# The middle of a three-part macaron block: clears moved, the two norms taken from one variance, work moved to ScalarE, and a scan with other pieces, masks and scaled rows

## The chip, the cores and the metric

One Trainium2 chip, 8 cores, one sequence of 256 tokens by 128 features on each; the cores do the same work on other data and don't talk to each other. A time is the device time of one execution in microseconds, that of the slowest core.

## The reference, cut to what matters

Each core computes a first stack of six attention and feed-forward layers, then a memory layer (the middle), then a stack of six again. The change lies in the middle:

```python
x = x + 0.5 * ffn_stack(layernorm(x))
x = x + memory(layernorm(x))               # the middle
x = x + 0.5 * ffn_stack(layernorm(x))

def memory(x, norm_weight, Wk, Wv, Wq, eta, Wout):
    x_norm = x * rsqrt(mean(x * x) + EPS_RMS) * norm_weight
    k, q = elu(x_norm @ Wk.T) + 1, elu(x_norm @ Wq.T) + 1      # 64 wide
    v = x_norm @ Wv.T                                          # 128 wide
    M = 0                                                      # 64 x 128
    for t in range(256):
        surprise = norm(v[t] - k[t] @ M)
        M = M + eta[:, None] * surprise * outer(k[t], v[t])
        M = (M - mean(M)) * rsqrt(var(M) + EPS_LN)             # over the whole of M
    return x + (q @ M) @ Wout.T
```

## The kernel before, in words

The five engines run programs of their own and meet at counters (semaphores). Activations are kept transposed, features on the partitions and tokens on the columns. The stacks work on half sequences in slots; the last slots of the first stack have no projection left, so GpSimd's last work there is `scale_scores` (L1372) of stream 11.

The **start of the middle** is a chain over all engines (`mid_start_pe`, `mid_start_act`, `mid_start_dve`, and the head of `scan_pool`). It makes the layer norm, the second norm, k, v and q, then sums over the features as products with a matrix of ones (sums of k, of e = eta k, of v, of v squared, and of products of neighbouring k and e). From them the scan's coefficients go into wide tables in SBUF: `terms` (258 rows of 40), `fac` (272 rows of 20), `carry` (257 of 4) and `w_rows` (33 of 40). Most of their places are constants, which GpSimd fills with memsets (L641 to L647) once the first stack is done. `masked` holds products of the rows `gram` with a pattern `own`. `keep_clock` issues spare products on TensorE. Counters `md_pe`, `md_act`, `md_dve` count the steps by hand-written numbers.

The **scan** (`scan_dve`, `scan_pe`, `scan_act`, `scan_pool`) never forms M in the loop: it carries ten numbers `res` from token to token. At each step t, in this order on VectorE: `res` (L528), the update of the answers held in `fac` ("bulk", L499), `cap` (L499, which waits for a root of ScalarE, L626), `carry` (L488, which waits for TensorE's coefficient product of `terms`, L605) and `poly` (L495). ScalarE turns `cap` into a row of `w_rows` (L633) for the next `res`; GpSimd makes the next row of `terms` (L712).

Steps come in 16 chunks of 16; c is the chunk and o the step in it. For a chunk TensorE makes products of `masked` in **pieces** (L571), which land in one bank for its first 8 steps and in another for its last 8. A finished chunk is **folded** into M in three turns: TensorE turns its weights (L583), VectorE scales rows with them (`e_scaled`, L507), TensorE makes the change of M (L588), VectorE adds it to `m`, TensorE makes answers from it (L592), VectorE adds them to `fac` (L516). The constants of order:

```python
FOLD_AT, FOLD_SEEN = (3, 6, 9), (3, 6, 8)
PIECE, PIECES = STEPS // 4, 4
PIECE_AT = (1, 10, 12, 14)
```

At a chunk's end GpSimd rescales by a factor f (VectorE, L553, at o = 13): `new_units` (L674, L678), a border row of `terms` (L718), held answers (L684), a weight row (L690).

Of the kernel before, what the change touches and what calls it, by code (L numbers as in the profile page):

```python
# [9 lines left out]
AX = mybir.AxisListType  # L10
# [40 lines left out]
def tables():  # L51
# [29 lines left out]
    bias[:, 2] = EPS_RMS  # L81
# [20 lines left out]
def build(nc, xT, w_qkv, w_o, w_1, w_2, smalls, scales, mem_w, consts, out, stacks=STACKS):  # L102
    ctx = ExitStack()
    with ctx:
# [92 lines left out]
        def mid_buffers():  # L197
            alloc = ExitStack()

            def sb(name, shape):  # L200
                return alloc.enter_context(nc.sbuf_tensor(name, shape, F32))
            return dict(
                yn=sb("yn", [128, SEQ]), msq=sb("msq", [128, SEQ]), mlog=sb("mlog", [128, SEQ]), mrs=sb("mrs", [128, 2, SEQ]),
                neg=sb("neg", [64, 2, SEQ]), qT=sb("qT", [64, SEQ]), vT=sb("vT", [128, SEQ]), mem_T=sb("mem_T", [128, SEQ]),
                eta=sb("eta", [64, 1]), ke=sb("ke", [64, PAIRS_HELD, 2]), e32=sb("e32", [64, NCH, ROWS]), va=sb("va", [128, NCH, ROWS]),
# [3 lines left out]
                gram=sb("gram", [128, NCH // TILE_CHUNKS, 2 * ROWS]), own=sb("own", [128, STEPS]),  # L209
                masked=sb("masked", [128, 2, STEPS, 2 * ROWS]), e_scaled=sb("e_scaled", [128, MEM]),  # L210
                fac=sb("fac", [128, PAIRS_HELD, FACTORS]), terms=sb("terms", [128, SEQ + 2, ROW]),
                carry=sb("carry", [128, SEQ + 1, 2, 2]), poly=sb("poly", [128, 2, ROW]), res=sb("res", [128, 4, RESULTS]), w_rows=sb("w_rows", [128, 2 * STEPS + 1, ROW]),
# [61 lines left out]
        CLEARS, ZEROS, Z_READY, STARTS, STARTS_POOL = 9, 9, 33, 45, 5  # L274

        FOLD_AT, FOLD_SEEN = (3, 6, 9), (3, 6, 8)
        PIECE, PIECES = STEPS // 4, 4
        PIECE_AT = (1, 10, 12, 14)
# [19 lines left out]
        def mid_start_pe(pe):  # L298
# [3 lines left out]
            pe.wait_ge(md_dve, 3)  # L302
            pe.matmul(bank_m[:, 0:SEQ], mean_w, skip[:, :], start=True, stop=True).then_inc(md_pe, 1)
            keep_clock(pe, 8, SPARE_MID)
            pe.wait_ge(md_act, 1)
            pe.matmul(bank_m[:, SEQ:2 * SEQ], mean_w, g.msq[:, :], start=True, stop=True).then_inc(md_pe, 1)
            keep_clock(pe, 16, SPARE_MID)
            pe.wait_ge(md_act, 4)
            pe.matmul(bank_t[:, 0:SEQ], mean_w, g.msq[:, :], start=True, stop=True).then_inc(md_pe, 1)
            keep_clock(pe, 14, SPARE_MID)  # L310
            pe.wait_ge(md_dve, 6)
            pe.matmul(bank_p[0][0:MEM, 0:SEQ], wk_T, g.yn[:, :], start=True, stop=True).then_inc(md_pe, 1)
            pe.matmul(bank_s[0][:, 0:SEQ], wv_T, g.yn[:, :], start=True, stop=True).then_inc(md_pe, 1)
# [12 lines left out]
            pe.wait_ge(md_dve, 13)
            pe.wait_ge(md_act, 10)
            pe.matmul(bank_s[0][:, 0:SEQ], g.ones[0:MEM, :], g.kk2[:, :], start=True, stop=True)
            pe.matmul(bank_s[0][:, SEQ:2 * SEQ], g.ones[0:MEM, :], g.ee2[:, :], start=True, stop=True).then_inc(md_pe, 1)

            pe.wait_ge(md_act, 11)
            for n in range(NCH // TILE_CHUNKS):
                last = pe.transpose(bank_t[:, MEM * n:MEM * (n + 1)],
                                    g.e32[:, TILE_CHUNKS * n:TILE_CHUNKS * (n + 1), :].rearrange("p c r -> p (c r)"), ident[0:MEM, 0:MEM])
# [8 lines left out]
            pe.wait_ge(md_act, 10)  # L343
            pe.wait_ge(md_dve, 17)
# [5 lines left out]
        def mid_start_act(act):  # L350
            act.wait_ge(md_dve, 4)
            act.activation(g.msq[:, :], x[:, :], ACT.Square).then_inc(md_act, 1)
            act.wait_ge(md_pe, 2)
            act.activation(g.mlog[:, :], bank_m[:, SEQ:2 * SEQ], ACT.Ln, bias=eps).then_inc(md_act, 1)
            act.wait_ge(md_act, 2)
            act.activation(g.mrs[:, 0, :], g.mlog[:, :], ACT.Exp, scale=-0.5).then_inc(md_act, 1)
            act.wait_ge(md_dve, 5)
            act.activation(g.msq[:, :], x[:, :], ACT.Square).then_inc(md_act, 1)
            act.wait_ge(md_pe, 3)
            act.wait_ge(md_act, 3)  # L360
            act.activation(g.mlog[:, :], bank_t[:, 0:SEQ], ACT.Ln, bias=eps_rms).then_inc(md_act, 1)
            act.wait_ge(md_act, 5)
            act.activation(g.mrs[:, 1, :], g.mlog[:, :], ACT.Exp, scale=-0.5).then_inc(md_act, 1)
            act.wait_ge(md_dve, 7)
# [1084 lines left out]
```

## Time and profile before

| | us |
|---|---|
| time, median of 3 runs | 897.32 |
| the runs | 895.70, 897.32, 911.14 |
| the profiled execution's own time | 896.37 |
| its span, slowest core (4) | 894.6 |
| spans of the other cores | 885.4 to 891.5 |

Of the span, TensorE's products are busy 84%, VectorE 77%, ScalarE 55%, GpSimd 38%; these are means over stages that differ. The granted TensorE clock is full in most of both stacks and half of it (1.2 GHz) in the scan. On core 4, whose rows stand below, the first stack ends at 284.4 us, the scan's first coefficient product starts at 320.46 and the scan ends at 614.2. In the rows, PE is TensorE, PEld its weight load, DVE VectorE, ACT ScalarE, POOL GpSimd; L605 is line 605 of the kernel.

### The profile page before, as it was taken

The page shows a single profiled execution, that of the slowest core. Times are in us where ns is not written, and L with a number is a line of the kernel's source. Part 1 is how long each engine was busy: PE and PEld are TensorE (multiplying, and loading weights), DVE is VectorE, ACT ScalarE, POOL GpSimd, SP SyncE. Part 2 cuts the span into 40 slices and gives each one's busy share as a digit, 9 for nine tenths or more (in the row PEclk, how much of TensorE's full clock was granted, in tenths as well). Part 3 has the DMA queues.
Part 4 walks back from the last instruction along what each step waited for, and adds up shares of the span by engine and source line. Part 5 has one row for each costly group of instructions (what it writes and reads, how often), then busy time and mean ns, then how long its engine had stood idle before and what let it go on. Part 6 is the DMA issues. An engine that isn't in the chain of part 4 may idle for free.

```text
span 894.6 us, 24675 instructions; the slowest of 8 cores (885.4 to 894.6 us)
## 1 busy us (share of the span) xinstructions
PE 749.0 (84%) x9226; PEld 521.7 (58%) x9226; DVE 684.6 (77%) x2343; ACT 493.2 (55%) x1209; POOL 341.5 (38%) x592
## 2 busy tenths in 40 slices
PE   4799999898988668878877888877699998899997
PEld 1466666566667445556655655554366666566666
DVE  3688778788872888788888888785588888777784
ACT  2467777676763224444444444443466766667774
POOL 1454544444442633232223222220444445444440
PEclk9799999999999755555555555555899999999999
DMA  8424262526360000000000000000325362525230
GB/s 246 113 47 132 52 179 52 169 56 161 79 184 2 1 0 1 1 1 0 1 0 1 1 1 1 1 1 0 100 68 139 83 179 53 173 47 176 55 100 8
DMA packets 41855, 59.59 MB, mean 67 GB/s; under 512 B 8588, under 2 KB 27016, under 8 KB 40200
## 3 DMA queue, kind: packets, MB, share of 16 engines
q1 hardware_dynamic: 41736, 58.01, 23.7%
q8 instruction: 73, 1.20, 0.6%
q14 instruction: 46, 0.38, 0.2%
HBM read 34.26 MB, written 0.13 MB: 38 GB/s over the span
## 4 chain that ended last, share of the span: by engine, by line
DVE 27%; issue 17%; PE 10%; POOL 10%; ACT 5%; POOLq 0%; DVEq 0%
DVE poly L495 5%; PE bank_o L605 4%; DVE cap L499 4%; DVE res L528 3%; ACT root L626 3%; POOL turned L1378 3%; POOL diff L1372 3%; DVE bank_o L488 2%; PE bank_s L571 2%; PE bank_p L571 2%; DVE prod L1217 1%; DVE prod L1213 1%; DVE ssq L1225 1%; DVE fac L499 1%; DVE ke L418 1%
## 5 line engine op out<-in xcount | busy, mean ns | idle before, releaser
L605 PE MATMUL bank_o<-terms,ones 128*128 128x40 f32 x512 | 162.6, 424 | 58.8 <-POOL terms L712 43.6
L605 PEld LDWEIGHTS bank_o<-terms,ones 128*128 128x128 f32 x512 | 127.2, 312 | 113.5 <-POOL terms L712 82.2
L864 PE MATMUL bank_p<-wqkv,xs 128*128 128x512 f32 x288 | 152.0, 639 | 19.2 <-DVE prod L1217 8.8
L1378 POOL TENSOR_TENSOR turned<-prod 128x512 f32<-128x512 f32 x96 | 120.2, 1272 | 90.5 <-DVE prod L1217 90.5
L712 POOL TENSOR_TENSOR terms<-fac 128x20 f32<-128x20 f32 x254 | 56.4, 222 | 192.7 <-DVE fac L499 191.6
L633 ACT ACTIVATE w_rows<-cap,res 128x20 f32<-128x20 f32 x256 | 80.0, 313 | 83.3 <-DVE cap L499 74.0
L626 ACT ACTIVATE root<-res 128x1 f32<-128x1 f32 x256 | 51.9, 203 | 88.1 <-DVE res L528 88.1
L1372 POOL TENSOR_TENSOR diff<-diff,rnorm 128x512 f32<-128x512 f32 x48 | 50.0, 1042 | 117.2 <-DVE diff L1245 117.2
L864 PEld LDWEIGHTS bank_p<-wqkv,xs 128*128 128x128 f32 x288 | 48.2, 194 | 76.6 <-DVE prod L1217 37.2
L1384 POOL TENSOR_TENSOR turned<-turned,rnorm 128x512 f32<-128x512 f32 x48 | 50.0, 1043 | 76.3 <-ACT rnorm L1075 76.0
L1067 ACT ACTIVATE sq<-bank_p 128x512 f32<-128x512 f32 x96 | 57.3, 597 | 35.8 <-PE bank_p L864 19.8
L499 DVE SCALAR_TENSOR_TENSOR cap<-res,root 128x1 f32<-128x1 f32 x255 | 56.4, 221 | 23.2 <-ACT root L626 0.3
L1213 DVE TENSOR_TENSOR prod<-bank_p,rots 128x512 f32<-128x512 f32 x96 | 65.9, 687 | 6.3 <-ACT sq L1067 5.4
L879 PE MATMUL bank_p<-const,turned 128*128 128x128 f32 x384 | 59.2, 278 | 12.9 <-DVE prod L1217 7.5
L495 DVE TENSOR_TENSOR_SCAN poly<-w_rows,bank_o 128x40 f32<-128x40 f32 x256 | 60.5, 236 | 8.8
L1217 DVE TENSOR_TENSOR prod<-bank_p,rots 128x512 f32<-128x512 f32 x96 | 65.5, 682 | 0.0
L1225 DVE TENSOR_REDUCE ssq<-sq 128x8 f32<-128x512 f32 x96 | 61.0, 678 | 0.0
L879 PEld LDWEIGHTS bank_p<-const,turned 128*128 128x128 f32 x384 | 44.0, 142 | 20.6 <-DVE prod L1217 14.8
L488 DVE TENSOR_TENSOR bank_o<-res,carry 128x4 f32<-128x4 f32 x256 | 42.4, 166 | 12.4 <-PE bank_o L605 10.7
L528 DVE TENSOR_TENSOR_SCAN res<-w_rows,poly 128x10 f32<-128x10 f32 x256 | 46.0, 180 | 7.6
L1236 DVE TENSOR_REDUCE smax<-bank_s 128x4 f32<-128x256 f32 x96 | 36.3, 420 | 18.3 <-PE bank_s L896 16.5
L926 PEld LDWEIGHTS bank_o<-v,probT 64*32 64x32 f32 x3072 | 34.3, 106 | 26.6 <-issue 26.6
(229 smaller groups left out, 1426.1 us busy)
## 6 DMA issues: line engine op xcount, KB each, us to landing
v<-v_rows SPq DMA_DIRECT2D x360, 64.0 KB
wqkv<-in_w_qkv SPq DMA_DIRECT2D x12, 1536.0 KB, 9.6
wo<-in_w_o SPq DMA_DIRECT2D x12, 512.0 KB, 5.8
w<-in_w SPq DMA_DIRECT2D x12, 341.0 KB
scale_in<-in_scales SPq DMA_DIRECT2D x12, 128.0 KB, 5.2
w<-in_w SPq DMA_DIRECT2D x12, 128.0 KB
const<-in_consts SPq DMA_DIRECT2D x1, 706.0 KB, 6.6
w<-in_w SPq DMA_DIRECT2D x12, 42.5 KB
```

Of the source, the lines that this page charges most:

```text
L495: dve.tensor_tensor_scan(g.poly[:, t % 2, :], w_row, bank_o[t % 2][:, 0:ROW], 0.0, ALU.mult, ALU.add).then_inc(scan_ready, 1)
L499: return dve.scalar_tensor_tensor(out=out, in0=in0, scalar=scalar, in1=in1, op0=op0, op1=op1)
L528: dve.tensor_tensor_scan(now, w_row[:, 0:RESULTS], g.poly[:, t % 2, SLOTS - 1:ROW:SLOTS], 0.0, ALU.mult, ALU.add).then_inc(scanned, 1)
L605: pe.matmul(bank_o[t % 2][:, 0:ROW], g.ones[:, :], g.terms[:, t, :], start=True, stop=True).then_inc(coef_full, 1)
L626: act.activation(g.root[:, t % 4:t % 4 + 1], now[:, TAU_AT:TAU_AT + 1], ACT.Sqrt).then_inc(root_done, 1)
L633: act.activation(g.w_rows[:, t % (2 * STEPS), :].rearrange("p (a b) -> p a b", b=SLOTS)[:, :, 1:3], g.cap[:, 0:1].unsqueeze(2).to_broadcas ...
L864: pe.matmul(bank_p[i % 2][:, :], xs[:, HALF * j:HALF * j + HALF], wqkv[:, p, at:at + GROUP], start=True, stop=True).then_inc(proj_full, 1)
L879: last = pe.transpose(bank_p[n % 2][:, 128 * c:128 * c + 128], turned[:, n, 128 * c:128 * c + 128], ident)
L1213: dve.tensor_tensor(prod[:, n % 2, 0, :].rearrange("p (h d) -> p h d", d=HEAD_DIM), bank, c_table, ALU.mult).then_inc(prod_done, 1)
L1217: dve.tensor_tensor(prod[:, n % 2, 1, :].rearrange("p (h r d) -> p h r d", h=GROUP_HEADS, r=2), swapped, s_table, ALU.mult)\
L1372: pool.tensor_tensor(d, d, rnorm[:, s % 2, u, 0, :].unsqueeze(2).to_broadcast([128, GROUP_HEADS, 64]), ALU.mult).then_inc(scaled_done, 1)
L1378: pool.tensor_tensor(turned[:, n, :], prod[:, n % 2, 0, :], prod[:, n % 2, 1, :], ALU.add).then_inc(turned_done, 1)
```

## The change

Nothing in the stacks' own work changes. The parts:

- **Clears.** `fac`, `carry` and `w_rows` are filled by `zero_held`, behind the last `scale_scores` of the first stack (`fac` in four quarters), in memory laid over buffers of the stack that are no longer read there; the buffers q and k of the stack change places for that. Of `terms` only the places that nothing else writes are cleared, with strides, in the old place. `own` is reduced at the kernel's very start.
- **Norms.** One centring product gives x minus its mean in PSUM; one variance gives both scales, by two logarithms and two exponentials.
- **Work of VectorE to ScalarE.** e = eta k, copies into `carry`, `fac` and `va`, squares, and multiples by constants. VectorE's steps at the start go from 45 to 32. The steps are counted by name.
- **Scan.** Five pieces in place of four, (first step, steps) as listed; the first three at o = 10, 12, 14 of the chunk before, the last two at o = 0 and 8 of the chunk itself. Folds at o = 2, 4, 6, on VectorE between bulk and `cap` instead of behind `poly`. `e_scaled` is made for all 128 partitions and not for the 32 of the chunk. f at o = 11. `masked` in eighths and not quarters, at o = 1, 5, 7, 9 of two chunks.

```diff
-            step(dve.tensor_tensor(x[:, :], skip[:, :], bank_m[:, 0:SEQ], ALU.subtract))
...
-            step(stt(g.yn[:, :], x[:, :], norm_w, g.mrs[:, 1, :], ALU.mult, ALU.mult))
...
+            stt(g.yn[:, :], centred, norm_w, g.mrs[:, 1, :], ALU.mult, ALU.mult)
+            need_act("scale")
+            tt(x[:, :], centred, g.mrs[:, 0, :], ALU.mult)
+            need_pe("k")
+            dve.tensor_scalar(g.neg[:, 0, :], bank_p[0][0:MEM, 0:SEQ], 0.0, None, ALU.min).then_inc(md_dve, 1)
...
-            need(step(dve.tensor_scalar(g.ke[:, 1:SEQ + 1, 1], g.ke[:, 0:SEQ, 0], g.eta[:, :], None, ALU.mult)))
...
+            act.wait_ge(md_dve, MD_DVE["k"])
+            act.activation(g.ke[:, 1:SEQ + 1, 1], g.ke[:, 0:SEQ, 0], ACT.Copy, scale=eta[:, :]).then_inc(md_act, 1)
...
+        def zero_held(pool):
+
+            quarter = PAIRS_HELD // 4
+            for n in range(4):
+                pool.memset(g.fac[:, quarter * n:quarter * (n + 1), :], 0.0).then_inc(zeroed, 1)
...
+            for buffer in (g.terms[:, 0:4, :], g.terms[:, SEQ:, :], g.terms[:, 4:SEQ, 0:ROW:8], g.terms[:, 4:SEQ, 4:ROW:8],
+                           g.terms[:, 4:SEQ, 11:30:2]):
+                pool.memset(buffer, 0.0).then_inc(zeroed, 1)
...
-        PIECE_AT = (1, 10, 12, 14)
...
+        FOLD_AT, FACTOR_AT = (2, 4, 6), STEPS - 5
+        PIECES = ((0, 3), (3, 3), (6, 2), (8, 4), (12, 4))
+        PIECE_AT = (10, 12, 14)
...
-                    dve.tensor_tensor(g.e_scaled[rows, :], g.e_rows[rows, n, :], bank_t[rows, 0:MEM], ALU.mult).then_inc(er_done, 1)
+                    dve.tensor_tensor(g.e_scaled[:, :], g.e_rows[:, n, :], bank_t[:, 0:MEM], ALU.mult).then_inc(er_done, 1)
...
+                if c >= 1 and o in FOLD_AT:
+                    if o == FOLD_AT[2]:
+                        dve.wait_ge(bulk_done, t)
+                    fold(c)[FOLD_AT.index(o)]()
...
+                if c < NCH - 1 and o in PIECE_AT:
                     piece(c + 1, PIECE_AT.index(o))
+                if 1 <= c < NCH and o in (0, 8):
+                    piece(c, 3 + o // 8)
...
+                        if a == STREAMS - 1:
+                            zero_held(pool)
```

TensorE at the border from chunk 0 to chunk 1; `bank_o0` and `bank_o1` take the coefficient products of even and odd steps, and the rows of `masked` are pieces. Before:

```order
L571 MATMUL bank_s1<-masked,va_rows 128x4x34
L605 MATMUL bank_o1<-terms,ones 128x40
L605 MATMUL bank_o0<-terms,ones 128x40
L605 MATMUL bank_o1<-terms,ones 128x40
L571 MATMUL bank_p0<-masked,va_rows 128x4x58
L605 MATMUL bank_o0<-terms,ones 128x40
L605 MATMUL bank_o1<-terms,ones 128x40
L583 MATMUL bank_t<-const,wc 32x64
```

And now:

```order
L607 MATMUL bank_s0<-masked,va_rows 128x2x46
L641 MATMUL bank_o1<-terms,ones 128x40
L641 MATMUL bank_o0<-terms,ones 128x40
L607 MATMUL bank_s1<-masked,va_rows 128x4x42
L641 MATMUL bank_o1<-terms,ones 128x40
L641 MATMUL bank_o0<-terms,ones 128x40
L619 MATMUL bank_t<-const,wc 32x64
```

The piece of 4 x 58 columns for the next chunk, which stood behind the product of o = 1, is gone; a piece of 4 x 42 columns of the same chunk stands behind the product of o = 0, and the weights are turned one step earlier.

VectorE in chunk 2, at the first turn of the fold. Before (o = 2 to 4):

```order
L528 SCALAR_TENSOR_TENSOR res<-w_rows,poly 128x10
L499 SCALAR_TENSOR_TENSOR fac<-bank_p,w_rows,fac 128x27x2
L499 SCALAR_TENSOR_TENSOR cap<-res,root 128x1
L488 TENSOR_TENSOR bank_o<-res,carry 128x2x2
L495 SCALAR_TENSOR_TENSOR poly<-w_rows,bank_o 128x40
L507 TENSOR_TENSOR e_scaled<-e_rows,bank_t 32x64
```

And now (o = 2):

```order
L557 SCALAR_TENSOR_TENSOR res<-w_rows,poly 128x10
L529 SCALAR_TENSOR_TENSOR fac<-bank_p,w_rows,fac 128x28x2
L537 TENSOR_TENSOR e_scaled<-e_rows,bank_t 128x64
L529 SCALAR_TENSOR_TENSOR cap<-res,root 128x1
L518 TENSOR_TENSOR bank_o<-res,carry 128x2x2
L525 SCALAR_TENSOR_TENSOR poly<-w_rows,bank_o 128x40
```

`e_scaled` now stands ahead of `cap` and covers all partitions; `m` (o = 4), the answers (o = 6) and f (o = 11) stand in the same place.

## Rows read from the trace of the kernel before

**Rows 1.** Busy time by stretch, the scan: start:end, length, engines' busy time, PE clock.

```profile
320.46:614.20 293.74, 236.52 (x726) 172.54 (x726) 239.31 (x1337) 131.66 (x511) 81.89 (x356) 0.50 0.00 1
```

**Rows 2.** Chain that ended last, start of the middle: start, length, what.

```profile
284.47 0.37 DVE own L401
...
286.27 0.43 DVE x L407
...
287.93 0.48 ACT mlog L354
...
288.88 0.44 DVE x L410
...
291.58 0.49 DVE yn L396
...
293.70 0.43 DVE ke L396
...
294.16 8.39 DVE ke L418
...
306.45 0.33 DVE na L439
306.78 0.52 DVE carry L440
...
313.33 0.64 DVE t L466
...
316.31 1.21 DVE terms L470
...
320.46 0.65 PE bank_o L605 x2
```

**Rows 3.** Instructions of line 647, GpSimd's memsets: ns least/median/most, starts, shapes.

```profile
L647 POOL MEMSET w_rows<- x4: 746/768/800, 291.2 to 293.0; 128x330 f32 x4
...
L647 POOL MEMSET terms<- x1: 8811/8811/8811, 293.6 to 293.6; 128x10320 f32 x1
```

**Rows 4.** Instructions in order of time, border of chunks 5 and 6 (t = 96 to 100).

```profile
429.39 0.65 PE L605 MATMUL bank_o<-terms,ones 128*128 128x40 f32 x2 [0.56 <-POOL terms L718]
...
430.38 0.65 PE L605 MATMUL bank_o<-terms,ones 128*128 128x40 f32 x2 [0.34 <-POOL terms L712]
...
431.15 0.17 DVE L488 TENSOR_TENSOR bank_o<-res,carry 128x4 f32<-128x4 f32 x1
...
431.25 1.11 PE L571 MATMUL bank_s<-masked,va_rows 32*128 32x232 f32 x2 [0.22 <-DVE fac L499]
...
431.62 0.18 DVE L528 TENSOR_TENSOR_SCAN res<-w_rows,poly 128x10 f32<-128x10 f32 x1
...
432.29 1.07 PE L605 MATMUL bank_o<-terms,ones 128*128 128x40 f32 x4
...
432.98 0.17 DVE L488 TENSOR_TENSOR bank_o<-res,carry 128x4 f32<-128x4 f32 x1 [0.68 <-PE bank_o L605]
...
433.45 0.18 DVE L528 TENSOR_TENSOR_SCAN res<-w_rows,poly 128x10 f32<-128x10 f32 x1
...
434.51 0.18 DVE L528 TENSOR_TENSOR_SCAN res<-w_rows,poly 128x10 f32<-128x10 f32 x1
434.61 0.26 DVE L499 SCALAR_TENSOR_TENSOR fac<-bank_p,w_rows,fac 128x54 f32<-128x54 f32 x1
...
434.96 0.23 DVE L499 SCALAR_TENSOR_TENSOR cap<-res,root 128x1 f32<-128x1 f32 x1
...
435.57 0.21 DVE L507 TENSOR_TENSOR e_scaled<-e_rows,bank_t 32x64 f32<-32x64 f32 x1
435.81 0.18 DVE L528 TENSOR_TENSOR_SCAN res<-w_rows,poly 128x10 f32<-128x10 f32 x1
```

**Rows 5.** Instructions in order of time, a piece of 168 columns in chunk 5.

```profile
425.18 0.93 PE L571 MATMUL bank_p<-masked,va_rows 32*128 32x168 f32 x2
...
426.04 0.65 PE L605 MATMUL bank_o<-terms,ones 128*128 128x40 f32 x2
```

More of the change, by code:

```diff
@@ L208, in mid_buffers @@
                 e_rows=sb("e_rows", [128, NCH // TILE_CHUNKS, MEM]), va_rows=sb("va_rows", [128, NCH // TILE_CHUNKS, DIM]),
-                gram=sb("gram", [128, NCH // TILE_CHUNKS, 2 * ROWS]), own=sb("own", [128, STEPS]),
+                gram=sb("gram", [128, NCH // TILE_CHUNKS, 2 * ROWS]),
                 masked=sb("masked", [128, 2, STEPS, 2 * ROWS]), e_scaled=sb("e_scaled", [128, MEM]),
-                fac=sb("fac", [128, PAIRS_HELD, FACTORS]), terms=sb("terms", [128, SEQ + 2, ROW]),
-                carry=sb("carry", [128, SEQ + 1, 2, 2]), poly=sb("poly", [128, 2, ROW]), res=sb("res", [128, 4, RESULTS]), w_rows=sb("w_rows", [128, 2 * STEPS + 1, ROW]),
+                vv=sb("vv", [128, SEQ]), poly=sb("poly", [128, 2, ROW]), res=sb("res", [128, 4, RESULTS]),
                 root=sb("root", [128, 4]), cap=sb("cap", [128, 1]), wc=sb("wc", [128, 2, STEPS]),
@@ L359, in mid_start_act, with by_chunk @@
[L359 to L362, printed above, removed]
-            act.activation(g.mrs[:, 1, :], g.mlog[:, :], ACT.Exp, scale=-0.5).then_inc(md_act, 1)
-            act.wait_ge(md_dve, 7)
+            def by_chunk(ap):
+                return ap.rearrange("p (c i) -> p c i", i=STEPS)
+            centred, variance = bank_m[:, 0:SEQ], bank_m[:, SEQ:2 * SEQ]
@@ new lines, in stt, with need, need_pe, need_act @@
+            def stt(out, in0, scalar, in1, op0, op1):
+                dve.scalar_tensor_tensor(out=out, in0=in0, scalar=scalar, in1=in1, op0=op0, op1=op1).then_inc(md_dve, 1)
+            def need(name):
+                dve.wait_ge(md_dve, MD_DVE[name])
+            def need_pe(name):
+                dve.wait_ge(md_pe, MD_PE[name])
+            def need_act(name):
+                dve.wait_ge(md_act, MD_ACT[name])
+            last = SEQ - 1
+            k, e = g.ke[:, :, 0], g.ke[:, :, 1]
+            centred = bank_m[:, 0:SEQ]
@@ L480, in mid_start_dve @@
+            dve.tensor_copy(g.res[:, 0, X_AT:X_AT + 1], vv[:, 0:1]).then_inc(md_dve, 1)
+            need("first")
             carry(dve, 1)
@@ L565, in piece @@
                 if n == 0:
-                    pe.wait_ge(masked_done, 4 * (at + 1))
+                    pe.wait_ge(masked_done, 4 if c == 0 else 8 * (at + 1))
                     wait(pe, bulk_done, STEPS * (c - 1))
-                first, width = 2 * (PIECE * n + 3), PIECE * 2 * ROWS
-                z = z_banks[c % 2][n // 2][:, width * (n % 2):width * (n % 2 + 1)].rearrange("p (i t) -> p i t", i=PIECE)
-                last = pe.matmul(z[:, :, first:], g.va_rows[rows, at, :], g.masked[rows, at % 2, PIECE * n:PIECE * (n + 1), first:],
+                if c == 0 and n == 3:
+                    pe.wait_ge(masked_done, 8)
+                step, steps = PIECES[n]
+                first, place = 2 * (step + 3), 2 * ROWS * (step % (STEPS // 2))
+                z = z_banks[c % 2][step // (STEPS // 2)][:, place:place + 2 * ROWS * steps].rearrange("p (i t) -> p i t", i=steps)
+                last = pe.matmul(z[:, :, first:], g.va_rows[rows, at, :], g.masked[rows, at % 2, step:step + steps, first:],
                                  start=True, stop=True)
-                if n % 2 == 1:
+                if (step + steps) % (STEPS // 2) == 0:
                     last.then_inc(z_full, 1)
```

336 lines of the change are left out of this document (171 added, 165 removed).

## The prediction, before the changed kernel was run

> **What bounds the kernel now.** I read the page's busy slices first, then the busy time by stretch, the chain of waits through the start of the middle, and the rows of the scan in order of time. The stacks keep their code, so their 600 us stand aside. The middle is bound by latency and not by any engine's throughput: in the scan VectorE is busy 239.31 of 293.74 us and TensorE runs at half its clock [rows 1], yet every step is a ring of dependent small operations. The reader should look for the plain step, which is the distance of two `res` rows: 433.45 to 434.51, 1.06 us [rows 4]. 256 such steps are 271.4, so the scan holds 293.74 - 271.4 = 22.3 us of extra waits [rows 1, 4]. The start of the middle runs from `own` at 284.47 to the first coefficient product at 320.46, 36.0 us, and one operation holds 8.39 of them: `ke` L418, where operations of like size on the same chain (`yn`, the first `ke`) take 0.4 to 0.5 [rows 2]. It begins at 294.16 and ends at 302.55, which is when GpSimd's memset of `terms` ends: 293.6 + 8.8 = 302.4 [rows 3].
>
> **The change part by part: the start.**
>
> *The head.* `own` goes: 0.37 saved. The centred x is read from PSUM, so the subtraction goes: 0.43. The second norm, from `x` (288.88) to `yn` (291.58), goes: 2.70 [rows 2]. Together 3.5. Against it: the second logarithm and exponential and the scaling of x now stand on VectorE's queue between `yn` and the minimum for k. From `mlog` to `x` it is 0.95 (287.93 to 288.88) and `x` adds 0.43, beside the product for k, which runs meanwhile and in the old chain is part of the 2.12 from `yn` to `ke` [rows 2]. I take 0.6 lost, between 0 and 1.4. The first `ke` then starts at 293.70 - 3.5 + 0.6 = 290.8.
>
> *The stall.* e = eta k moves to ScalarE; L418 and its 8.39 go. What is late next is a chain of three hops, e on ScalarE, its sum on TensorE, the scaled sum on ScalarE, and then `na`. One hop each of VectorE, TensorE and ScalarE is 287.93 - 286.27 = 1.66 (from `x` over the variance product to `mlog`) [rows 2]; I price the three hops alike. So `na` starts at 290.8 + 0.46 (the distance of `ke` L396 and L418) + 1.66 = 292.9, and not at 306.45.
>
> *From `na` to the scan.* Before: 320.46 - 306.45 = 14.01 [rows 2]. ScalarE takes two copies like `carry` (0.52 each), the squares of L466 (0.64) and L470 (1.21): 2.89 [rows 2]. Some constants' multiples go as well, the making of q comes behind `na`, and the coefficient steps that are left run beside eight masks of GpSimd; I let these cancel. 14.01 - 2.89 = 11.1, so the scan's first product starts at 304.0: **16.5 us** earlier. I hold 14 to 19 possible. The cover that may be gone: ScalarE gets eleven more operations here; fifteen of them, behind its table load, at 0.4 to 0.5 (`mlog`) are 6 to 7 us, and if the load ends some 4 us behind the first `ke` (an estimate from its three waits), they end at 301 to 302, some 2 us before they are wanted.
>
> *The clears.* `w_rows` took 0.768 for 330 spaced places, 2.3 ns each; `terms` 8.811 for 10320 dense ones, 0.85 ns [rows 3]. The new clearing of `terms` is 5040 spaced places and 240 dense: between 4.5 us (dense rate) and 11.9 (spaced rate). I take the spaced row, which is of its kind: from about 286 to 298. VectorE no longer has an operation like L418 under it; GpSimd's masks and ScalarE's square into `terms` come at about 298, so a clear at the slow end costs 0 to 1. `zero_held` runs in the 18 us in which GpSimd stood idle ahead of the middle, some 9 us of memsets. VectorE's work there reads PSUM, reduces, or takes two inputs; `x` L410 (0.44, 288.88) ran inside the old memset of `fac` unharmed [rows 2]. I cost it at nothing; if reciprocals behave like L418 instead, they wait a quarter of `fac` (1.2) to all 9.
>
> The Trainium skill ("SBUF — State Buffer", section "Who interferes with whom") says that a VectorE instruction in a two-port mode and any GpSimd instruction shut each other out, that two SBUF inputs clash only with a GpSimd instruction that reads SBUF, and that who issues first blocks the other to its end. The 8.39 of L418 agrees. The same section speaks against the last part of the new start: VectorE's final seven operations have two SBUF inputs, and eight masks and two products of GpSimd read SBUF beside them. What that gives stands with the rivals.
>
> *The very start.* `own`, 0.37, now delays the first centring of x: +0.4.
>
> **The change part by part: the scan.** In the order of its price:
>
> *The piece at o = 1.* It waits for bulk, starts at 431.25, and the next coefficient product starts at 432.29; the step at its end is 433.45 - 431.62 = 1.83, or 0.77 more than plain [rows 4]. There are 14, so 10.8 us. It goes. In its place a piece of 168 columns follows the product of o = 0. A piece of 168 columns holds the next product off for 426.04 - 425.18 = 0.86 [rows 5]. Behind the product at 429.39 (0.65 long) that ends at 430.90, where the next product started at 430.38, which had 431.15 - 430.38 - 0.69 = 0.08 to spare (0.69 is what `carry` needs from the product's start: 432.29 to 432.98 after the piece) [rows 4]. So 0.4 is lost there, between 0.1 and 0.77. Saved: 14 x 0.37 = 5.2, and some 0.5 in chunk 0, whose two pieces are made ahead or smaller. The pieces of 174, 156 and 92 columns against 200, 168 and 136 I set equal, at 0 to 0.1 a step.
>
> *`e_scaled`.* The old one starts at 435.57 and `res` at 435.81, a step of 1.30 for 1.06: 0.24 [rows 4]. It is so in 11 chunks; in the four whose rows begin at partition 0 the step is plain. The new one begins at partition 0 always: 11 x 0.24 = 2.6 saved.
>
> *The folds' new place.* Between bulk (434.61 + 0.26) and `cap` (434.96) VectorE has 0.09 free [rows 4]. An operation of 0.21 there pushes `cap` by 0 to 0.2, and `cap` is on the ring. But behind `poly` there is no gap at all, and the 22.3 holds the old cost. I take even.
>
> *The rest.* 22.3 - 10.8 - 2.6 = 8.9 us of extra waits lie at the chunk borders (units and the border row, which hold the product at 429.39 back by 0.56 [rows 4]), at the folds and at the larger pieces. The units move three steps ahead of the border row, and the answers lose a wait on themselves. I take 3.5 of the 8.9, between 0 and 5.
>
> Scan: 5.2 + 0.5 + 2.6 + 3.5 = **11.8**, between 5 and 14.
>
> **The sum.** 896.37 (the profiled execution; its span is 894.6 and it lies 0.95 under the median 897.32) - 16.5 + 0.4 - 11.8 = **868.5**; I forecast 868.
>
> **The rivals.**
>
> *The start ends on another engine.* The last seven operations of VectorE wait for GpSimd's masks and products as the page's rule has it: each can rise from 0.64 to 1.21, as L466 and L470 differ [rows 2], 7 x 0.57 = 4 at most; or ScalarE's queue or spaced clears end late. It takes 3: 871. For it: L470 itself. Against: ten of the old operations had the same company.
>
> *The border piece is as dear as the old one.* If 0.77 stays, the 5.2 goes: 874. For it: 0.08 to spare. Against: the old piece waited for bulk too.
>
> *`zero_held` holds VectorE in the tail of the first stack.* At worst 9 us, likelier 4: 872. Against: `x` L410.
>
> *The scan does not do what it says.* The waits only change places, in the ring of `res`, root, `cap` and the row: nothing but the start is won: 880.
>
> *Slower.* A fold now stands ahead of `cap`, and waits there for a product of TensorE that was issued behind the coefficient product of the same step. If that product ends after bulk, the ring waits for TensorE three times in each of 15 chunks. A plain step holds 1.06; a full missed round each time is 45 x 1.06 = 48: 868 + 48 = 916. It decides from some 0.4 on by which TensorE would have to lag; I find the coefficient product of step t already issued when step t - 1 takes it, so the fold's product has nearly a step. It must cost over 0.6 a fold to eat the gain.
>
> **How the numbers follow.** Forecast as summed 0.62; the start's end 0.13; dear border piece 0.12; `zero_held` 0.05; waits moved 0.06; slower 0.02. For 8 in 10 I take in the bounds of the start (14 to 19), of the scan (5 to 14) and the first three rivals, and leave out the last two: 861 to 877. A measurement of this kernel tells about 2% from no change, so faster means below 879.4. Only the last two rivals come near or over that: faster 0.92, within 2% 0.06, slower 0.02.
>
> **What would show it.** In the changed profile: no operation of VectorE longer than 1.3 us in the start, memsets of `fac` in the slots ahead of it, `na` 13 to 14 us earlier relative to the stack's end, and the first coefficient product 19 to 20 us after the stack's end. In the scan: a `res` distance of 1.06 at `e_scaled` in every chunk, about 1.4 at o = 1, and no 1.83. Wrong would make it: a step of 1.2 or more at o = 2, 4, 6 and 11, where the folds and f stand ahead of `cap`; ScalarE ending the start; VectorE waiting in the tail of the first stack.

## The result, and the profile after

The changed kernel takes **866.86 us** (median of 4 runs, 864.89 to 868.67), beside 896.68 of the kernel before on the same chip: ratio 0.968, 95% interval 0.9661 to 0.9698. 868 was forecast. In some executions the cores of one die run at a lower clock and take some per cent longer; a time here is the median of all executions, a ratio that of the undisturbed ones. The profiled execution took 865.41 us; its rows below are of core 3, the slowest, where the first stack ends at 283.03.

The eight cores of one kernel differ by up to 9 us, but not in the middle. Counted from the end of `skip`, with which its chain begins, to the first `res` of the loop, and from the first `res` to the last, the middle is a ruler that reads to 0.2 us:

| us, least and most of 8 cores | before | after |
|---|---|---|
| `skip` to first `res` | 36.25 to 36.28 | 19.74 to 19.76 |
| scan, first to last `res` | 292.29 to 292.51 | 280.38 to 280.58 |
| last `res` to the core's end | 277.2 to 280.6 | 276.6 to 281.9 |

So the start lost 16.5 us, and 17.1 from the stack's last operation, since `own` and two small operations on eta no longer stand ahead of `skip`; the scan lost 11.95 on the two cores shown. With 1.9 for the two stacks, which differ by that much from core to core, that is the 30.96 between the profiled executions.

The scan's stretch, as [rows 1] (start:end, length, busy time of PE, PEld, DVE, ACT, POOL, PE clock):

```profile
301.97:583.79 281.82, 241.92 (x756) 180.87 (x756) 235.74 (x1337) 131.41 (x510) 84.28 (x372) 0.50 0.00 1
```

11.92 us went, and only 3.6 of them from VectorE's busy time: waits were won. The start in order of time, answering to [rows 2] (start, length, engine, line, operation, in brackets the idle time before and who ended it):

```profile
286.40 0.48 DVE L424 SCALAR_TENSOR_TENSOR yn<-bank_m,memw,mrs 128x256 f32<-128x256 f32 x1 [2.67 <-ACT mrs L374]
...
289.11 0.42 DVE L424 SCALAR_TENSOR_TENSOR ke<-bank_p,neg 64x256 f32<-64x256 f32 x1 [0.48 <-ACT neg L380]
...
289.56 0.54 ACT L385 ACTIVATE ke<-ke,eta 64x256 f32<-64x256 f32 x1
...
290.80 0.70 PE L332 MATMUL bank_p<-vT,ones 128*128 128x256 f32 x2
290.90 0.39 ACT L389 ACTIVATE t<-bank_o 128x256 f32<-128x256 f32 x1
...
291.53 0.42 DVE L421 TENSOR_TENSOR na<-t,bank_p 128x256 f32<-128x256 f32 x1 [0.43 <-PE bank_p L332]
...
296.64 3.32 POOL L697 TENSOR_TENSOR masked<-gram,own 128x128 f32<-128x128 f32 x4 [4.46 <-ACT gram L406]
...
298.29 0.79 DVE L421 TENSOR_TENSOR terms<-t,yn 128x256 f32<-128x256 f32 x1
...
299.92 1.11 POOL L707 TENSOR_TENSOR terms<-fac,z 128x255 f32<-128x255 f32 x1
300.11 1.80 PE L607 MATMUL bank_p<-masked,va_rows 32*128 32x174 f32 x6 [4.46 <-POOL masked L697]
300.30 0.17 DVE L508 COPY res<-vv 128x1 f32<-128x1 f32 x1
...
300.99 0.84 POOL L708 TENSOR_TENSOR terms<-fac,z 128x254 f32<-128x254 f32 x1
...
301.97 0.62 PE L641 MATMUL bank_o<-terms,ones 128*128 128x40 f32 x2
```

e = eta k is one ScalarE operation of 0.54; the 8.39 is gone, and `na` starts 8.50 us after the stack's end (22.07 before). VectorE ends at 300.47, but the first coefficient product starts at 301.97, behind GpSimd's products (they end at 301.83) and TensorE's first pieces (301.91). The clears, answering to [rows 3] (ns least/median/most, first and last start, shapes):

```profile
L692 POOL MEMSET terms<- x5: 170/2385/2947, 284.5 to 289.2; 128x1260 f32 x2, 128x160 f32 x1, 128x80 f32 x1, 128x2520 f32 x1
```

```profile
L677 POOL MEMSET fac<- x4: 1231/1231/1232, 266.0 to 269.5; 128x1360 f32 x4
```

The clears of `terms` took 7.72 us together, and nothing waited for them. The border of two chunks, answering to [rows 4, 5]:

```profile
407.00 0.65 PE L641 MATMUL bank_o<-terms,ones 128*128 128x40 f32 x2 [0.51 <-POOL terms L760]
...
407.57 0.92 PE L607 MATMUL bank_p<-masked,va_rows 32*128 32x168 f32 x2
...
408.15 0.18 DVE L557 TENSOR_TENSOR_SCAN res<-w_rows,poly 128x10 f32<-128x10 f32 x1
...
408.43 1.28 PE L641 MATMUL bank_o<-terms,ones 128*128 128x40 f32 x4
...
409.11 0.17 DVE L518 TENSOR_TENSOR bank_o<-res,carry 128x4 f32<-128x4 f32 x1 [0.29 <-PE bank_o L641]
...
409.59 0.18 DVE L557 TENSOR_TENSOR_SCAN res<-w_rows,poly 128x10 f32<-128x10 f32 x1
...
410.65 0.18 DVE L557 TENSOR_TENSOR_SCAN res<-w_rows,poly 128x10 f32<-128x10 f32 x1
...
410.93 0.21 DVE L537 TENSOR_TENSOR e_scaled<-e_rows,bank_t 128x64 f32<-128x64 f32 x1
...
411.72 0.18 DVE L557 TENSOR_TENSOR_SCAN res<-w_rows,poly 128x10 f32<-128x10 f32 x1
```

The 168 columns hold TensorE for 0.86 behind a product that was late by the border row, and the step at its end is 409.59 - 408.15 = 1.44. The step with `e_scaled` is plain, 1.07. Over the whole kernel, TensorE's idle time ahead of the coefficient products fell to 38.2 us from 58.8 (count, busy us and mean ns, idle us and what ended most of it):

```profile
L641 PE MATMUL bank_o<-terms,ones 128*128 128x40 f32 x512 | 165.4, 425 | 38.2 <-POOL terms L754 30.2
```

### The profile page after: what moved, and what is told of

Its sections match the earlier page's. It is cut to its first block, busy times and chain, and to the rows that moved or that the text cites. A ratio compares the mean times of both kernels' runs of the same rounds, so it can differ in the third digit from the quotient of the medians.

```text
span 863.6 us, 24703 instructions; the slowest of 8 cores (855.6 to 863.6 us)
## 1 busy us (share of the span) xinstructions
PE 747.1 (87%) x9221; PEld 524.8 (61%) x9221; DVE 664.9 (77%) x2330; ACT 498.7 (58%) x1222; POOL 341.2 (40%) x613
## 4 chain that ended last, share of the span: by engine, by line
DVE 34%; issue 29%; POOL 17%; PE 12%; ACT 7%; DMA 1%; POOLq 0%; DVEq 0%; SPq 0%
POOL turned L1421 6%; POOL diff L1415 6%; DVE poly L525 6%; PE bank_o L641 4%; DVE res L557 4%; DVE cap L529 4%; DVE prod L1256 3%; DVE ssq L1268 3%; DVE prod L1260 3%; ACT root L662 3%; DVE bank_o L518 2%; POOL turned L1427 2%; DVE o L1304 2%; DVE ssq L1272 2%; DVE fac L529 2%
## 5 line engine op out<-in xcount | busy, mean ns | idle before, releaser
L641 PE MATMUL bank_o<-terms,ones 128*128 128x40 f32 x512 | 165.4, 425 | 38.2 <-POOL terms L754 30.2
L1102 ACT ACTIVATE v_rows<-bank_p 128x512 f32<-128x512 f32 x48 | 28.6, 595 | 35.6 <-PE bank_p L906 35.6
## 6 DMA issues: line engine op xcount, KB each, us to landing
wqkv<-in_w_qkv SPq DMA_DIRECT2D x12, 1536.0 KB, 10.4
```

The source lines that it names most:

```text
L641: pe.matmul(bank_o[t % 2][:, 0:ROW], g.ones[:, :], g.terms[:, t, :], start=True, stop=True).then_inc(coef_full, 1)
```

## The experiments

The scan is told in distances of `res` by step (mean of chunks 1 to 14 on the slowest core, us; a plain step is 1.05 to 1.06). "o = 3" is the distance from the `res` of o = 3 to the next.

| kernel | o=0 | 1 | 2 | 3 | 4 | 5 | 8 | 10 | 12 | scan |
|---|---|---|---|---|---|---|---|---|---|---|
| before | 1.06 | 1.83 | 1.06 | 1.24 | 1.06 | 1.08 | 1.06 | 1.22 | 1.05 | 292.33 |
| b_pieces | 1.43 | 1.06 | 1.06 | 1.24 | 1.06 | 1.08 | 1.56 | 1.06 | 1.14 | 293.44 |
| after | 1.42 | 1.06 | 1.06 | 1.06 | 1.12 | 1.06 | 1.05 | 1.21 | 1.05 | 280.38 |
| a_small_pieces | 1.06 | 1.26 | 1.06 | 1.07 | 1.16 | 1.25 | 1.28 | 1.06 | 1.05 | 284.62 |
| a_piece_later | 1.06 | 1.07 | 1.06 | 1.24 | 1.19 | 1.06 | 1.05 | 1.21 | 1.05 | 279.16 |
| a_best | 1.07 | 1.06 | 1.06 | 1.24 | 1.19 | 1.06 | 1.05 | 1.06 | 1.17 | 277.92 |

### The start: the stall alone (b_two_input) and the clears alone (b_clears)

```diff
-  dve.tensor_scalar(g.ke[:, 1:SEQ + 1, 1], g.ke[:, 0:SEQ, 0], g.eta[:, :], None, ALU.mult)
+  dve.tensor_tensor(g.ke[:, 1:SEQ + 1, 1], g.ke[:, 0:SEQ, 0], g.eta[:, :].to_broadcast([MEM, SEQ]), ALU.mult)
```

> The kernel before with one edit: e = eta k is made on VectorE by a product of two SBUF tensors (eta spread along the row) in place of a product with a number per partition; the values are the same. Theory: the 8.38 us of this one operation are a lock-out by GpSimd's memset of terms, which the form of the operation brings on. Then it takes 0.4 to 0.5 us, but the same memset stands behind as the next wait, since the scaled sum t waits for all clears: VectorE idles until about 302.4 and starts that step 3.1 us earlier than before. 3.1 us less: 893.6 us. Rival: any VectorE operation is held by the memset, or the operation waits for something else: still 8 us, 896.7. Second rival: the whole 8 us are won: 888.7.

```diff
+  if a == STREAMS - 1:
+      zero_held(pool)
...
-  for buffer, value in ((g.fac[:, :, :], 0.0), (g.carry[:, :, 0, 0], 1.0), (g.carry[:, :, 0, 1], EPS), (g.carry[:, SEQ, 1, :], 0.0),
...
+  pool.memset(g.terms[:, :, :], 0.0).then_inc(zeroed, 1)
```

`fac`, `carry` and `w_rows` are cleared and laid out in memory as in the changed kernel; `terms` stays one dense memset in its old place.

> The kernel before with the clears of fac, carry and w_rows moved behind the first stack's last GpSimd work, as the change has it; terms stays one dense memset at the head of the middle, and the product e = eta k stays as it was. Theory: the memset of terms then runs from about 285.8 to 294.6, so the product that began at 294.16 waits 0.5 us and not 8; 7.5 us less: 889. Rival: the early memsets hold VectorE in the tail of the first stack and give 1 to 9 us back: 890 to 898.

b_two_input: 894.44, ratio 0.9955 (0.9937 to 0.9974); the start 32.5 for 36.3. b_clears: 889.75, ratio 0.9919 (0.9893 to 0.9945); the start 28.5. The memset of `terms` and VectorE in b_two_input, in order of time:

```profile
293.30 8.76 POOL L647 MEMSET terms<- 128x10320 f32 x1
293.85 0.42 DVE L418 TENSOR_TENSOR ke<-ke,eta 64x256 f32<-64x256 f32 x1
...
302.19 0.42 DVE L436 TENSOR_SCALAR t<-bank_o 128x256 f32<-128x256 f32 x1 [5.23 <-POOL terms L647]
```

The same multiplication under the same memset takes 0.42 us once it has two SBUF tensors for inputs, and 8.39 with one and a scalar [rows 2, 3]. So it was the form that was held. On all eight cores of the kernel before, and in b_clears, where the memset ends sooner, the held multiplication ends 0.14 to 0.15 us behind the end of the memset. The Trainium skill ("SBUF — State Buffer", section "Who interferes with whom") says that a VectorE instruction in a two-port mode and a GpSimd instruction shut each other out, the one issued first blocking the other to its end, and that one with two SBUF inputs contends only with a GpSimd instruction that reads SBUF. The 8.39 and the 0.42 under a memset agree; the profile does not show an operation's mode. The stall was worth only 3.7 of its 8.39, as L436 waits for the same memset by its counter; with the clears moved, 7.8 go.

### What ends the new start (a_products_first)

```diff
+  pool.tensor_tensor(g.terms[:, 1:SEQ, T_2VZ], g.fac[:, 1:SEQ, F_V], g.z1[:, 1:], ALU.mult).then_inc(start_pool, 1)
+  pool.tensor_tensor(g.terms[:, 2:SEQ, T_P], g.fac[:, 2:SEQ, F_V], g.z2[:, 2:], ALU.mult).then_inc(start_pool, 1)
   for part in range(4):
       mask_rows(0, part)
-  pool.tensor_tensor(g.terms[:, 1:SEQ, T_2VZ], g.fac[:, 1:SEQ, F_V], g.z1[:, 1:], ALU.mult).then_inc(start_pool, 1)
-  pool.tensor_tensor(g.terms[:, 2:SEQ, T_P], g.fac[:, 2:SEQ, F_V], g.z2[:, 2:], ALU.mult).then_inc(start_pool, 1)
```

> The changed kernel with GpSimd's two products into terms ahead of its first masks at the start of the middle. GpSimd is idle there from 292.2 to 296.6, and the products' inputs are made by 294.6. Theory: GpSimd no longer ends the start, but TensorE's three pieces, which wait for the first masks, do (301.9 against 302.0), so the scan starts at most 0.3 us earlier; the second half of the masks comes 1.5 us earlier and the wait of 1.03 us at the second step goes: 1 us less, 865.8. Rival: the products shut VectorE's sums of two inputs out while they run and the start ends 1 to 2 us later: 868.

867.84, ratio 0.9688 (0.9665 to 0.971): not told apart from the changed kernel. The start, from `skip` to `res`, is 19.86, 0.1 longer, the scan 279.9, 0.5 shorter (its first step, from `res` to `res`, is 1.36 and not 2.09, as the masks behind the first four are made earlier). GpSimd and VectorE, in order of time:

```profile
296.50 0.86 POOL L703 TENSOR_TENSOR terms<-fac,z 128x255 f32<-128x255 f32 x1 [2.54 <-ACT fac L397]
296.56 1.08 DVE L421 TENSOR_TENSOR ze<-mlog,mem_T 128x255 f32<-128x255 f32 x1
...
298.43 4.88 POOL L697 TENSOR_TENSOR masked<-gram,own 128x128 f32<-128x128 f32 x8
...
300.34 0.85 DVE L424 SCALAR_TENSOR_TENSOR terms<-vT,ze 128x255 f32<-128x255 f32 x1
...
303.65 0.17 DVE L508 COPY res<-vv 128x1 f32<-128x1 f32 x1
```

GpSimd ends early, but now VectorE ends the start: several of its additions and products take between 0.8 and 1.1 while GpSimd reads (`ze` L421 takes 1.08, and 0.42 in the changed kernel, where GpSimd was idle beside it). GpSimd pays too: the first four masks of the changed kernel took 3.32 us, 0.83 each, and later in its scan they take 0.39 each. In these two orders the time went from one engine to the other. That is the rival that was expected, at 0.1 us and not at 1 to 2.

### `e_scaled` for all rows (b_rows128, a_rows32)

```diff
-  dve.tensor_tensor(g.e_scaled[rows, :], g.e_rows[rows, n, :], bank_t[rows, 0:MEM], ALU.mult)
+  dve.tensor_tensor(g.e_scaled[:, :], g.e_rows[:, n, :], bank_t[:, 0:MEM], ALU.mult)
```

> The kernel before with one edit: the scaled rows of the fold are made for all 128 partitions in place of the chunk's 32. Theory: an operation whose rows don't begin at partition 0, as its neighbours' do, starts only when VectorE is empty, and so does the next one; 0.24 us in 11 chunks goes, 2.6 us less: 894.1, and every step at o = 4 is 1.06. Rival: the wait is for TensorE's turned weights, or four times the rows cost more: steps of 1.30 stay, 896.7 or more.

a_rows32 is the same edit backwards, in the changed kernel.

> The changed kernel with the scaled rows made for the chunk's 32 partitions again, in the new place ahead of cap. Theory: the operation is held until bulk has ended and holds cap until it has ended itself, so cap comes 0.1 to 0.2 us later in the 11 chunks whose rows begin elsewhere than at partition 0: 1.1 to 2.2 us more, 868.5. Rival: the gap ahead of cap hides it: 866.9.

b_rows128: 894.25, ratio 0.9954 (0.9934 to 0.9973); the scan 288.8, 3.6 shorter, 2.7 of it at o = 3 (1.06 in every chunk) and some 0.5 at o = 6. a_rows32: 870.88, ratio 0.9702 (0.9682 to 0.9723); the scan 2.1 longer: o = 2 is 1.22 to 1.26 in the 11 chunks whose rows begin at partition 32, 64 or 96, and 1.06 in the four that begin at 0. The small operation is dear by where it begins, in either place and order. The rows of the kernel before show how, in chunk 5, where the rows begin at partition 0, and in chunk 6, where they begin at 32:

```profile
417.12 0.24 DVE L495 TENSOR_TENSOR_SCAN poly<-w_rows,bank_o 128x40 f32<-128x40 f32 x1
417.27 0.18 DVE L507 TENSOR_TENSOR e_scaled<-e_rows,bank_t 32x64 f32<-32x64 f32 x1
...
435.30 0.24 DVE L495 TENSOR_TENSOR_SCAN poly<-w_rows,bank_o 128x40 f32<-128x40 f32 x1
435.57 0.21 DVE L507 TENSOR_TENSOR e_scaled<-e_rows,bank_t 32x64 f32<-32x64 f32 x1
```

In chunk 5 `e_scaled` starts before `poly` has ended (417.36); in chunk 6 it starts behind the end (435.54), and so does the `res` behind it (435.81, after 435.78).

The Trainium skill ("VectorE: DVE Perf Modes", section "Two Vector instructions with no wait between them") says that an instruction whose input or output starts in another group of 32 partitions than that of the last instruction which read or wrote the same memory starts only when VectorE has finished all earlier ones. These rows and the 0.2 agree.

### The folds' place (a_folds_behind)

```diff
   polynomials(dve, t + 1, w_row)
+  if c >= 1 and o in FOLD_AT:
...
+      fold(c)[FOLD_AT.index(o)]()
```

> The changed kernel with VectorE's three turns of the fold behind poly, as before, at the changed steps o = 2, 4, 6. Theory: there is no gap behind poly and a gap of 0.09 us ahead of cap; the change of m costs 0.19 in place of 0.07 and the answers 0.08 in place of 0.04, the scaled rows nothing in either place: 15 x 0.16 = 2.4 us more, 869.3. Rival: the place is worth nothing, and only the start partition of the scaled rows was: 866.9.

869.43, ratio 0.9692 (0.9676 to 0.9708). The scan is 1.0 longer (281.4): per chunk 17.64 for 17.57. 2.4 was expected; of the 2.6 between the medians the scan shows 1.0 only.

### The pieces alone (b_pieces), and smaller ones (a_small_pieces)

```diff
-  PIECE_AT = (1, 10, 12, 14)
+  PIECES = ((0, 3), (3, 3), (6, 2), (8, 4), (12, 4))
+  PIECE_AT = (10, 12, 14)
...
+  if 1 <= c < NCH and o in (0, 8):
+      piece(c, 3 + o // 8)
```

> The kernel before with the pieces of the change alone: three small ones at o = 10, 12, 14 of the chunk before and two at o = 0 and 8. Theory: the step at o = 2 falls from 1.83 to 1.06 in 14 chunks, and the step at o = 1 rises by about 0.4; 5.5 us less: 891.2. Rival: the piece at o = 0 costs what the one at o = 1 did, since the border's products are late already: 896.7.

```diff
-  PIECES = ((0, 3), (3, 3), (6, 2), (8, 4), (12, 4))
+  PIECES = tuple((2 * n, 2) for n in range(8))
+  PIECE_AT, PIECE_OWN = (8, 10, 12, 14), (1, 3, 5, 7)
```

> The changed kernel with eight pieces of two steps in place of five: four at o = 8, 10, 12, 14 of the chunk before, four at o = 1, 3, 5, 7 of the chunk itself. Theory: a piece costs the step only what it holds the next coefficient product off beyond TensorE's slack; none of these has over 116 columns, so the 0.38 at o = 1 and the 0.15 at o = 11 go: about 7.5 us less than the changed kernel, 859.4. Rival: the 0.38 at o = 1 belongs to GpSimd's border row and held answers, and stays: 2 us less, 865; and eight fixed costs of a piece in place of five could cost more than they save: 868.

Both missed. b_pieces: 901.84, ratio 1.0058 (1.0037 to 1.008), slower. Its o = 1 went from 1.83 to 1.06 and its o = 0 from 1.06 to 1.43, as priced; but o = 8 went from 1.06 to 1.56. TensorE and VectorE there:

```profile
439.93 0.63 PE L593 MATMUL bank_t<-ke,m 64*128 64x32 f32 x2
...
440.49 0.81 PE L572 MATMUL bank_p<-masked,va_rows 32*128 32x136 f32 x2
...
441.24 1.07 PE L606 MATMUL bank_o<-terms,ones 128*128 128x40 f32 x4
...
441.92 0.17 DVE L488 TENSOR_TENSOR bank_o<-res,carry 128x4 f32<-128x4 f32 x1 [0.41 <-PE bank_o L606]
```

The fold's answers and a piece stand behind the same coefficient product, 1.3 us together, and `carry` waits 0.41 for the next product. The changed kernel has that piece in the same place and 1.05 there, with the folds two steps ahead of it; so has a_folds_behind. So the pieces' new places are worth what was priced only with the folds at their new steps; the folds' steps alone, in the kernel before, have no run.

a_small_pieces: 874.94, ratio 0.9749 (0.9725 to 0.9773); its scan is 4.2 longer than the changed kernel's. From one chunk:

```profile
411.78 0.72 PE L607 MATMUL bank_p<-masked,va_rows 32*128 32x84 f32 x2
...
412.43 0.65 PE L641 MATMUL bank_o<-terms,ones 128*128 128x40 f32 x2
...
413.01 0.42 PE L619 MATMUL bank_t<-const,wc 128*32 128x64 f32 x2
413.08 0.31 ACT L667 ACTIVATE w_rows<-cap,res 128x20 f32<-128x20 f32 x1 [0.30 <-DVE cap L529]
413.12 0.17 DVE L518 TENSOR_TENSOR bank_o<-res,carry 128x4 f32<-128x4 f32 x1
```

A piece has a large fixed price: 0.72 us for 84 columns, 0.82 for 136, 0.92 for 168, 1.11 for 232 [rows 4]; so about 0.5 us and 2.6 ns a column. The 84 columns still hold TensorE for 0.65, where 168 hold it for 0.86. With a job in each of the steps from o = 1 to 8 and not in every second one, the lateness isn't made good in the step between.

### The dear border piece (a_piece_later), and the best of all (a_best)

```diff
-  if 1 <= c < NCH and o in (0, 8):
+  if 1 <= c < NCH and o in (3, 8):
```

> The changed kernel with one edit: the piece of 168 columns that stands behind the coefficient product of o = 0 stands behind that of o = 3. Theory: in the changed kernel's scan the one dear step is o = 0 to 1, 1.43 us for 1.06, since the piece holds TensorE for 0.9 us in the step whose product already came late from the border row (0.51 us behind GpSimd). Behind the product of o = 3 no border row is late; it stands between the weights' turn (0.42) and the change of memory (0.69), and the next product is then some 0.24 late against 0.25 to spare: 0 to 0.1 lost. The scan, 280.4 us from its first res to its last, loses 14 times 0.36 and gets back at most 14 times 0.1: 275.4 to 277, and the whole about 862. Rival 1: the late border row alone makes the dear step; it stays at 1.3 or more and the scan at 280. Rival 2: two jobs of TensorE in neighbouring steps cost 0.2 to 0.5 as in the kernels with two-step pieces and with pieces beside the old folds; the scan stays at 278 to 282.

867.4, ratio 0.9667 (0.9654 to 0.9681), against 0.968 of the changed kernel: not told apart by time. In the table, o = 0 fell to 1.06 in full (rival 1 falls), but o = 3 rose by 0.18 and o = 4 by 0.07: the scan is 1.2 shorter, where 3.4 to 5 were expected. TensorE and `carry`:

```profile
411.24 0.92 PE L607 MATMUL bank_p<-masked,va_rows 32*128 32x168 f32 x2
411.56 0.16 DVE L518 TENSOR_TENSOR bank_o<-res,carry 128x4 f32<-128x4 f32 x1
412.02 0.18 DVE L557 TENSOR_TENSOR_SCAN res<-w_rows,poly 128x10 f32<-128x10 f32 x1
412.10 0.65 PE L641 MATMUL bank_o<-terms,ones 128*128 128x40 f32 x2
412.68 0.68 PE L624 MATMUL bank_m<-va_rows,e_scaled 32*64 32x128 f32 x2
412.79 0.17 DVE L518 TENSOR_TENSOR bank_o<-res,carry 128x4 f32<-128x4 f32 x1
```

The piece ends a row of jobs without a pause (weights' turn, product, piece, product, change of memory), so its product comes at 412.10 and `carry` 0.18 behind its plain place, 0.59 after `res`. That is rival 2, at the low end of its price.

```diff
-  PIECES = ((0, 3), (3, 3), (6, 2), (8, 4), (12, 4))
+  PIECES = ((0, 2), (2, 3), (5, 3), (8, 4), (12, 4))
```

The edits of a_piece_later and a_products_first are in it too.

> The changed kernel with three edits: the piece of 168 columns behind the product of o = 3; the first three pieces of 116, 162 and 144 columns (2, 3 and 3 steps) and not 174, 156 and 92; GpSimd's two products ahead of its first masks. Theory: the step from o = 10 to 11, 1.21 us behind the piece of 174 columns, becomes 1.06 to 1.1, as the one behind 156 columns is now (15 times 0.1 to 0.15, some 2 us); the second step of the scan 1.37 and not 2.09 (0.7); the dear border step goes but for 0 to 0.1 (4 to 5 us); the start stays at 19.8. Scan about 273.5, between 272.5 and 276; the whole about 860. Rival: the piece of 162 columns and its neighbours lag as the one of 174 did, and the piece behind o = 3 costs what it saved: scan 278 to 280, the whole 865 to 867.

866.17 (864.18 to 866.94), ratio 0.9649 (0.9632 to 0.9667). Its scan is 277.6 to 277.9, 2.5 to 2.8 shorter than the changed kernel's: the shortest of all, though the whole can't be told from it by its time. A scan of 273.5 and 860 in all were expected; it came near the rival's 278 and 865 to 867. o = 10 became plain with 116 columns, but o = 12 rose to 1.17 with 162. The number of columns alone doesn't set this price: at o = 12, 168 columns cost nothing in the kernel before and 156 cost 0.09 in b_pieces. In the kernels of the table with 156 columns or more there, what goes with it is the step at o = 10: where that is late (1.21 or 1.22), the piece at o = 12 costs nothing, and where it is plain, the piece costs 0.09 or 0.11. Chunk 0 of the kernel before shows the same: o = 8 is late (1.38 with 232 columns), o = 10 plain with 200, o = 12 late again (1.18 with 168). So a late step seems to leave the next piece more room, and of the 0.15 saved at o = 10, 0.11 came back at o = 12; no run tests that by itself.

### The part that no edit touches (b_spare32)

b_pieces is 5 us slower, its scan only 1.1. The rest lies in the second stack: from the last `res` to the end it has 277.7 to 284.8 us on its cores (277.2 to 280.6 before). There TensorE stands idle ahead of the products of L927 (L926 before) with nothing that the profile shows to wait for. The waits of the second stack, one row of b_pieces (core 7: us in total, times, longest):

```profile
PE bank_o L927 <- issue: 5.2, 2, 2.9
```

and of the kernel b_spare32 below (core 5); the kernel before has 1.4 in one (cores 0 and 4):

```profile
PE bank_o L926 <- issue: 2.7, 3, 1.6
```

```diff
-  keep_clock(pe, 16, SPARE_MID)
+  keep_clock(pe, 48, SPARE_MID)
```

> The kernel before with 32 more spare products on TensorE in the wait for ke L418, where it is idle for 5.39 us (16 of them take 1.91 us, so 32 take 3.8). It does no other work. Asked: the kernel before with the new pieces was 4 to 5 us slower, of which the scan explains 1.05; the rest lay in the second stack, which no edit touched, as gaps of TensorE of 2.6 to 3.1 us with nothing waited for, ahead of products of L927. That kernel has 32 more product records ahead of the second stack. Theory: the number of TensorE's instructions ahead of the second stack sets where its code arrives late; then the second stack is 2 to 4 us longer on the slow cores, with single gaps over 2.5 us, and the whole is about 900. Rival: the number does nothing, and the whole stays at 897, with gaps of up to 1.6 as in the kernel before. In both the scan stays at 292.4 and the start at 36.3 or a little less, as TensorE may keep its full clock longer.

899.85, ratio 1.0014 (0.9995 to 1.0032): no difference that can be told by the time, and no gap over 1.6. Yet from the last `res` to the end its cores take 277.9 to 283.4 us, where the longest of the kernel before has 280.6, each in the one execution that was profiled. The theory asked for a second stack 2 to 4 us longer, with gaps over 2.5: three cores are 1.8 to 2.8 over that longest one, and no gap is so long. That the number of TensorE's instructions ahead is the cause is neither shown nor excluded, and what makes these gaps stays open. It also leaves open the part of a_small_pieces that its scan doesn't explain (some 4 of 8 us).

## Why the prediction was right, term by term

**The start**, forecast 16.5, measured 17.1. The first product came 18.9 us behind the stack's end, just outside the 19 to 20 that was named. *Head:* the first `ke` was put 6.4 us behind the stack's end and came 6.1 behind it. *Stall:* `na` was put 8.5 behind it and came 8.50 behind it, but that it fits so well is luck: from `ke` to `na` it took 2.42 for 2.12, which the head's 0.3 makes up for. The three hops themselves took 1.73 for the 1.66 (289.56 to 291.29, the end of the scaled sum L389); `na` then waited for something that the forecast did not have, the sum of v, which stands behind the sum of e on TensorE and ends at 291.50 (L332). b_two_input and b_clears show that the stall was a held form and a wait for the same memset. *From `na` on:* 10.4 for 11.1. The sum is right, but two things behind it were not foreseen as they came. The rival "the start ends on another engine" came true for 1.5 us (VectorE ends at 300.47, the product starts at 301.97), since GpSimd's first four masks took 3.32 us beside VectorE; less work on VectorE made up for it. And ScalarE's spaced writes into `fac` and `carry` take 0.7 where its dense ones take 0.4 (`fac` L396 0.73, `va` L386 0.36), which stayed hidden.

**The clears.** 7.7 us, between the bounds 4.5 and 11.9, and not at the spaced rate that I took. `zero_held` cost nothing: under its memsets no operation of VectorE takes over 0.69 us on any core, and those of 0.69 are reductions that took as long before. This reciprocal ran inside the memset of `fac`, and so the rival on it falls:

```profile
266.03 4.75 POOL L677 MEMSET fac<- 128x1360 f32 x4
...
267.50 0.20 DVE L1295 RECIPROCAL rsum<-psum 128x8 f32<-128x8 f32 x1
```

**The very start.** `own` (0.24 us) delays the first x by some 0.16; 0.4 was taken.

**The scan**, forecast 11.8, measured 11.95. By term, from the table of steps:

| term | forecast | measured |
|---|---|---|
| border piece, o = 0 and 1, chunks 1 to 15 | 5.2 | 5.39 |
| chunk 0 | 0.5 | -0.24 |
| `e_scaled`, 11 chunks | 2.6 | 2.69 |
| the rest | 3.5 | 4.11 |

The forecast has 14 new border pieces for the 14 old ones; there are 15, as chunk 15 has one too. The price of the new border piece, 0.4 a chunk for 0.36 measured, came from the lateness of the border product and the 0.86 that the piece holds, and a_piece_later shows that it is the piece in that place: 0.36 goes when it goes. **Chunk 0 is the term that failed.** Its two pieces in the loop are neither ahead nor smaller: 168 and 136 columns stand behind the first and the third product in both kernels. The one behind the first product now waits for masks that GpSimd makes behind its products (0.70 us), and the step from the first `res` to the second is 2.09 for 1.36; a_products_first, which makes those masks earlier, has 1.36 there. The 0.5 that was forecast is there, but from another piece: the 232 columns for chunk 1 that stood at o = 8 are gone (1.05 for 1.38).

The folds' place was called even; a_folds_behind shows 1.0 us for the new place, which lies in the rest. The rest was a choice between 0 and 5, and that it came near is luck. By steps, 2.4 of it lie at o = 4 to 9, where the fold's second and third turn stood (o = 6 and 9) and stand now (4 and 6), and 1.5 at o = 14 and 15. The reason given for it, units ahead of the border row, is not borne out at the border product, which still waits 0.51 us for that row (0.56 before); what won the 1.5 no run separates.

The steps that were named as signs of a mistake (o = 2, 4, 6 and 11) are 1.06, 1.12, 1.09 and 1.05. So the rival on the slow side, folds ahead of `cap` waiting for TensorE, did not come about.

What I had not priced at all is that the parts lean on one another. By themselves the pieces' new places bring nothing (b_pieces: the scan 1.1 longer), since a fold's old step stands in their way at o = 8.

## What to carry to other kernels

Price the jobs of an engine in a tight loop by the gap that it has between two of its deadlines, and place them with a free step between; a job's fixed part doesn't shrink with its size, so smaller pieces in more places can cost more. A saving at one place can come back at the next, as 0.11 of 0.15 us did in a_best. Where GpSimd and VectorE work side by side, look at the form of each operation and not at its length: under a memset, a scalar operand in place of a second tensor made 8.39 us of 0.42. And where cores differ, measure the changed stretch on every core: here it repeats to 0.2 us, while the whole moves by several.

## What was not expected of the hardware

A memset of 1260 places, every eighth word, took 2.4 us and one of 2520, every second word, took 2.95, so the price per place (1.9 and 1.2 ns) isn't one number; 330 spaced places had 2.3 and dense ones 0.85 [rows 3]. And a part of the program that no edit touches, the second stack, took up to 284.8 us in one kernel and 280.6 in another, with TensorE idle for up to 2.9 us at a time with no wait in the profile.
